# Attention and MoE block on eight cores: another order of weight chunks and cut pieces, and of the first two attention iterations

## What was changed

The chunk of the first query weights moves one place forward in the stream of chunks: latents, queries, keys instead of latents, keys, queries. Pieces are now defined per chunk by `chunk_pieces`: the latent chunk in five pieces that pair column halves, the key chunk in three, the value chunk by halves of the heads; all other chunks keep two pieces of two quarters. A product waits for the pieces that its blocks lie in. ScalarE's and VectorE's lists ahead of the loop and in iterations 0 and 1 are reordered; TensorE takes `values(3)` ahead of `queries(3)`, and turns the probabilities of iteration 2 behind them. From iteration 2 on, ScalarE cuts three pieces ahead of the exponentials where it cut two, VectorE still two. The diff, with the helpers `piece_of`, `raw_piece`, `cut_piece` and `cut` left out where they only pass the new form of a piece on:

```diff
 def weight_stream():
-    stream = [("lat", 0), ("k", 0), ("q", 0), ("q", 1), ("v", 0)]
+    stream = [("lat", 0), ("q", 0), ("k", 0), ("q", 1), ("v", 0)]
     for i in range(NG):
         stream += [("o", j) for j in PROJECTED[i][0] + PROJECTED[i][1]]
         if i + 2 < NG:
...
-BY_QUARTERS = 1
-
-
-def piece_quarters(c):
-    return 1 if c < BY_QUARTERS else 2
-
-
-
 DIRECT = 2
 CUT = [c for c, (what, i) in enumerate(STREAM) if what != "q" or i >= DIRECT]
 CUT_AT = {c: n for n, c in enumerate(CUT)}
-PIECES = [(c, q) for c in CUT for q in range(0, quarters(c), piece_quarters(c))]
-PIECE_AT = {(c, q + j): n for n, (c, q) in enumerate(PIECES) for j in range(piece_quarters(c))}
+def chunk_pieces(c):
+    whole, first, second = slice(0, QUARTER), slice(0, QUARTER // 2), slice(QUARTER // 2, QUARTER)
+    return {"lat": [((0,), first), ((1,), first), ((2, 3), first), ((0, 1), second), ((2, 3), second)],
+            "k": [((0, 2), first), ((0, 2), second), ((1, 3), whole)],
+            "v": [((0, 2), whole), ((1, 3), whole)]}.get(STREAM[c][0], [((q, q + 1), whole) for q in range(0, quarters(c), 2)])
+PIECES = [(c, *piece) for c in CUT for piece in chunk_pieces(c)]
+PIECE_AT = {(c, q, block): n for n, (c, qs, cols) in enumerate(PIECES) for q in qs
+            for block in range(cols.start // P, cols.stop // P)}
 def pieces_to(what):
-    return sum(c <= AT[what] for c, _ in PIECES)
+    return sum(c <= AT[what] for c, _, _ in PIECES)
...
-        def is_cut(c, q):
-            return cut_done, PIECE_AT[c, q] + 1
+        def is_cut(c, cols):
+            blocks = range(cols.start // P, cols.stop // P)
+            return cut_done, 1 + max(PIECE_AT[c, block // (QUARTER // P), block % (QUARTER // P)] for block in blocks)
...
                 sp.dma_start(x_in[t][:], x[t * P:(t + 1) * P]).then_inc(x_landed[t], 16)
             for c in range(len(STREAM)):
                 chunk(c)
-                if c == AT["q", 0]:
+                if c == AT["k", 0]:
                     sp.dma_start(mask[:], mask_in).then_inc(mask_landed, 16)
                 if c == AT["q", 2]:
                     sp.dma_start(w_g[:], w_gate.rearrange("p (c e) -> p c e", c=CH)).then_inc(gate_landed, 16)
...
             def weights(c, cols):
-                pe.wait_ge(*is_cut(c, cols.start // QUARTER))
+                pe.wait_ge(*is_cut(c, cols))
                 slot = CUT_AT[c] % CUT_SLOTS
                 return cut_hi[slot][:, cols], cut_lo[slot][:, cols]
...
             for i in range(NG):
                 before, behind = PROJECTED[i]
-                turn_probs(i)
+                if i != 2:
+                    turn_probs(i)
                 if i < 2:
                     late_keys(2 * i + 4)
                 for g in before:
...
                 if i + 1 < NG:
                     scores(i + 1)
                 attend(i)
+                if i == 1:
+                    values(3)
                 if i + 2 < NG:
                     queries(i + 2)
-                if i < 2:
-                    values(i + 2)
+                if i == 0:
+                    values(2)
                 for g in behind:
                     project(g, (2, 3) if g in before else range(HPG))
+                if i == 1:
+                    turn_probs(2)
                 if i + 2 < NG:
                     turn_queries(i + 2)
             project(NG - 1, range(HPG))
...
             xT_low()
             xT_low_half(0)
             xT_low_half(1)
-            cut(4)
-            latents_out(0, 1)
-            latents_out(1, 1)
+            cut(5)
+            for j in range(4):
+                latents_out(j, 1)
+            lat_low(0)
             cut(2)
-            latents_out(2, 1)
-            lat_low(0)
-            lat_low(1)
             nc.vector.tensor_scalar(x_in[0][:], x_in[0][:], mean_var[:, X0, 0:1], None,
                                     ALU.subtract).then_inc(x_centred, 1)
+            lat_low(1)
             dve.wait_ge(mask_landed, 16)
             row_max(0)
             cut(2)
             normalise_probs(0)
-            cut(2)
+            cut(1)
             v_low(0)
+            cut(1)
             v_low(1)
+            cut(1)
             for i in range(NG):
-                todo = pieces_to(TO_CUT[i]) - n_cut[0] - (i >= NG - 2)
+                todo = pieces_to(TO_CUT[i]) - n_cut[0] - (i in (0, NG - 2, NG - 1))
                 pT_low(i)
+                if i == 1:
+                    cut(1)
                 if i + 1 < NG:
                     row_max(i + 1)
-                cut(min(2, todo))
+                cut(2)
                 if i + 1 < NG:
                     normalise_probs(i + 1)
+                if i == 1:
+                    v_low(3)
                 o_low(i)
-                if i < 2:
-                    v_low(i + 2)
-                cut(todo - min(2, todo))
+                if i == 0:
+                    cut(1)
+                    v_low(2)
+                    continue
+                cut(todo - (3 if i == 1 else 2))
             n_router = [NE]
...
                     copy(lat[LAT * r:LAT * r + LAT, :, :, head * 32:head * 32 + 32], src[:, r]).then_inc(lat_act_done, 1)
             def lat_high(part):
-                act.wait_ge(lat_act_done, 10)
-                high(lat_dve_done, 6, lat_hi[part][:], lat[:, part, :, :], lat_hi_done)
+                act.wait_ge(lat_act_done, 8)
+                high(lat_dve_done, 8, lat_hi[part][:], lat[:, part, :, :], lat_hi_done)
             def k_out(g):
                 act.wait_ge(k_mm, g + 1)
...
             cut(2)
             act.wait_ge(xT_lo_done, 1)
             copy(xT_own[:], psT[:, 0, :].rearrange("p (c q) -> p c q", c=CH)).then_inc(xT_own_done, 1)
+            cut(3)
+            for j in range(4):
+                latents_out(j, 0)
+            lat_high(0)
             cut(2)
-            latents_out(0, 0)
-            latents_out(1, 0)
-            cut(2)
-            latents_out(2, 0)
-            latents_out(3, 0)
-            latents_out(3, 1)
-            lat_high(0)
-            lat_high(1)
             q_turn_out(0)
             k_out(0)
+            lat_high(1)
             k_out(1)
+            cut(1)
             k_out(2)
             k_out(3)
-            cut(2)
+            cut(1)
             exponentials(0)
+            cut(1)
             q_turn_out(1)
-            cut(2)
             v_high(0)
+            cut(1)
             v_high(1)
+            cut(1)
             for i in range(NG):
-                todo = pieces_to(TO_CUT[i]) - n_cut[0] - (i >= NG - 2)
+                todo = pieces_to(TO_CUT[i]) - n_cut[0] - (i in (0, NG - 2, NG - 1))
                 pT_high(i)
+                if i == 1:
+                    cut(1)
                 if i < 2:
                     late_k_out(2 * i + 4)
-                cut(min(2, todo))
+                cut(2 if i < 2 else 3)
                 if i + 1 < NG:
                     exponentials(i + 1)
                 o_high(i)
+                if i == 1:
+                    v_high(3)
+                    cut(1)
                 if i + 2 < NG:
                     q_out(i + 2)
-                if i < 2:
-                    v_high(i + 2)
-                cut(todo - min(2, todo))
+                if i == 0:
+                    cut(1)
+                    v_high(2)
+                else:
+                    cut(todo - (4 if i == 1 else 3))
                 if i + 2 < NG:
                     q_turn_out(i + 2)
             cut(1)
```

More of the change, by code:

```diff
@@ L242, in used_up, with piece_of, raw_piece, cut_piece @@
                     "gu": (gu_mm, i + 1), "dn": (d_mm, i + 1)}[what]
-        def is_cut(c, q):
-            return cut_done, PIECE_AT[c, q] + 1
[L247 to L251, removed]
+        def is_cut(c, cols):
+            blocks = range(cols.start // P, cols.stop // P)
+            return cut_done, 1 + max(PIECE_AT[c, block // (QUARTER // P), block % (QUARTER // P)] for block in blocks)
+        def piece_of(tile, piece):
+            _, qs, cols = piece
+            step = qs[1] - qs[0] if len(qs) > 1 else 1
+            return tile[:].rearrange("p (q k) -> p q k", k=QUARTER)[:, qs[0]:qs[-1] + 1:step, cols]
+        def raw_piece(piece):
+            return piece_of(raw[piece[0] % RAW_SLOTS], piece)
+        def cut_piece(slots, piece):
+            return piece_of(slots[CUT_AT[piece[0]] % CUT_SLOTS], piece)
         def lat_view(bank, e):
@@ L270, in chunk @@
                 if before in CUT_AT:
-                    sp.wait_ge(cut_done, sum(k <= before for k, _ in PIECES))
+                    sp.wait_ge(cut_done, sum(k <= before for k, _, _ in PIECES))
                 elif before >= 0:
@@ L604, in cut @@
             def cut(n):
-                for c, q in PIECES[n_cut[0]:n_cut[0] + n]:
+                for piece in PIECES[n_cut[0]:n_cut[0] + n]:
                     n_cut[0] += 1
                     dve.wait_ge(hi_done, n_cut[0])
```

(9 more changed lines are left out.)

## The computation

```python
x = x + layernorm(attention(layernorm(x), Wq, Wk_down, Wv_down, Wk_up, Wv_up, Wo))
x = x + layernorm(ffn(layernorm(x), gate_w, w_gate_up, w_down, shared_w_gate_up, shared_w_down))

def attention(h, ...):                 # x is (4, 256, 512); 32 heads of 128, 8 key/value heads
    q = h @ Wq.T
    lat = concat_per_head(h @ Wk_down.T, h @ Wv_down.T)     # 8 heads x 64
    k_cmp, v_cmp = split(lat, 2)
    k, v = k_cmp @ Wk_up.T, v_cmp @ Wv_up.T                 # repeated for 4 query heads each
    return softmax(causal(q @ k.T / sqrt(128))) @ v @ Wo.T
# ffn: a shared SwiGLU of width 512 plus 2 of 16 routed SwiGLU experts of width 128
```

## The kernel as it stood

| | us |
|---|---|
| time, median of 3 | 159.71 (159.68 to 159.85) |
| the profiled execution, its own time | 160.15 |
| its span (slowest core) | 158.3 |
| TensorE (PE) busy | 148.9 (94%) |
| VectorE (DVE) busy | 135.8 (86%) |
| ScalarE (ACT) busy | 114.9 (73%) |

### Its profile

How to read it: one execution, slowest core, us unless ns; L and a number is a source line. 1 busy time by engine, 2 the same in 40 slices (tenths; PEclk the granted TensorE clock), 3 DMA queues, 4 the chain that set the end, 5 groups by cost and what they waited for, 6 DMA issues and landing times.

```text
span 158.3 us, 2597 instructions; the slowest of 8 cores (157.5 to 158.3 us)
## 1 busy us (share of the span) xinstructions
PE 148.9 (94%) x882; PEld 129.0 (82%) x882; DVE 135.8 (86%) x319; ACT 114.9 (73%) x213; POOL 3.6 (2%) x12
## 2 busy tenths in 40 slices
PE   6879999999999999999999999999999999999970
PEld 6679999898888688888888888887877888888870
DVE  1866744899898999989899898998899999999864
ACT  3165865989798989888897986963765898777600
POOL 1300000000000000000000000011000000000001
PEclk9999999999999999999999999999999999999999
DMA  6999999999999999997786748473699499970001
GB/s 142 149 380 276 331 327 325 337 329 333 344 331 323 333 335 298 232 261 224 228 224 132 248 132 215 132 203 116 159 235 324 150 259 290 315 234 32 0 0 66
DMA packets 6636, 36.83 MB, mean 233 GB/s; under 512 B 864, under 2 KB 1248, under 8 KB 3040
## 3 DMA queue, kind: packets, MB, share of 16 engines
q1 hardware_dynamic: 6480, 36.54, 76.4%
q10 hardware_dynamic: 144, 0.13, 0.2%
HBM read 36.41 MB, written 0.26 MB: 232 GB/s over the span
## 4 chain that ended last, share of the span: by engine, by line
PE 78%; DMA 9%; DVE 6%; ACT 2%; SPq 1%; issue 1%; DVEq 0%; ACTq 0%
DMA raw<-w_q 9%; PE psS L322 6%; PE psS L326 6%; PE psS L323 6%; PE psQ L323 5%; PE psQ L326 5%; PE psQ L322 5%; PE psS L446 4%; PE psW L322 4%; PE psW L323 4%; PE psW L326 3%; DVE cut_lo L609 3%; PE psS L445 3%; PE psX L359 2%; PE psQ L359 2%; PE psX L384 2%
## 5 line engine op out<-in xcount | busy, mean ns | idle before, releaser
L609 DVE TENSOR_TENSOR cut_lo<-raw,cut_hi 128x1024 fp32r<-128x1024 f32 (+1 forms) x66 | 76.2, 1186 | 6.8 <-ACT cut_hi L856 6.6
L856 ACT ACTIVATE cut_hi<-raw 128x1024 fp32r<-128x1024 f32 (+1 forms) x66 | 64.8, 1031 | 1.6 <-DMA raw<-w_lat 1.5
L922 ACT ACTIVATE probs<-probs,nmax 128x128 f32<-128x128 f32 (+1 forms) x32 | 14.2, 445 | 3.4 <-DVE nmax L675 3.3
L322 PE MATMUL psS<-cut_hi,xT_hi 128*128 128x512 f32 x40 | 16.1, 402 | 0.1
L323 PE MATMUL psS<-cut_lo,xT_hi 128*128 128x512 f32 x40 | 15.8, 394 | 0.0
L326 PE MATMUL psS<-cut_hi,xT_lo 128*128 128x512 f32 x40 | 15.5, 396 | 0.0
L322 PE MATMUL psW<-cut_hi,o_hi 128*128 128x512 f32 x32 | 13.2, 411 | 0.4 <-issue 0.4
L323 PE MATMUL psW<-cut_lo,o_hi 128*128 128x512 f32 x32 | 12.6, 394 | 0.0
L338 PE MATMUL psX<-ident 128*128 128x128 f32 x66 | 9.6, 311 | 1.6 <-POOL ident L300 1.6
L856 ACT ACTIVATE hid_hi<-psT 128x256 fp32r<-128x256 f32 x10 | 3.8, 384 | 9.7 <-PE psT L569 9.7
L338 PEld LDWEIGHTS psX<-ident 128*128 128x128 f32 x66 | 9.3, 226 | 1.7 <-POOL ident L300 1.6
(11 more groups left out here) (184 smaller groups left out, 328.8 us busy)
## 6 DMA issues: line engine op xcount, KB each, us to landing
raw<-w_gu SPq DMA_DIRECT2D x10, 1024.0 KB, 6.7
raw<-w_q SPq DMA_DIRECT2D x8, 1024.0 KB, 16.7
raw<-w_o SPq DMA_DIRECT2D x8, 1024.0 KB, 12.1
raw<-w_dn SPq DMA_DIRECT2D x10, 512.0 KB, 4.7
raw<-w_lat SPq DMA_DIRECT2D x2, 512.0 KB, 8.8
raw<-w_k SPq DMA_DIRECT2D x1, 1024.0 KB, 11.5
raw<-w_v SPq DMA_DIRECT2D x1, 1024.0 KB, 19.2
x_own<-x SPq DMA_DIRECT2D x1, 256.0 KB, 3.3
```

The costliest lines, as they stand in the source:

```text
L322: nc.tensor.matmul(dst, hi_l, hi_r, start=start and n == 0, stop=False)
L609: nc.vector.tensor_tensor(cut_piece(cut_lo, c, q), raw_piece(c, q), fp(cut_piece(cut_hi, c, q)), ALU.subtract).then_inc(cut_done, 1)
L856: return nc.scalar.activation(dst, src, ACT.Copy)
L922: nc.scalar.activation(p, p, ACT.Exp, bias=nmax[:, i:i + 1], accum_out=rsum[:, i:i + 1]).then_inc(exp_done, 1)
```

## Expected

TensorE, busy 149 of 158 us, sets the end, so only its waits before 55 us can go: 0.6 + 0.6 + 0.4 + 0.2 = 1.8 us at most, less 0.5, net 1.3; likeliest 158.4 us, range 157.8 to 159.5.

## On the chip

Change in run time: -0.94%.

| | before | after |
|---|---|---|
| time, median, us | 159.75 (159.68 to 159.85, 4 runs) | 158.42 (158.29 to 158.53, 4 runs) |
| ratio to before, 95% interval | | 0.9906 [0.9886, 0.9927] |
| the profiled execution's own time, us | 160.15 | 158.38 |
| its span, us | 158.3 | 156.6 |

What follows compares the result with a forecast made beforehand.

Steps and rivals of the forecast that it cites:

- Scores of the third iteration: TensorE's 0.6 us wait for `q_turned`, behind two pieces on ScalarE, should vanish with only one ahead of the value copy.
- The first output projection: TensorE's 0.4 us wait for the fourth value half goes, since that half is now made ahead of queries(3).
- a new wait on the probabilities turned later: At turn_probs(2), now behind values and queries, TensorE would wait 0.3 to 0.6 us for VectorE's probabilities.
- VectorE ahead by less: At turn_probs(2), TensorE would be 1.4 us ahead and VectorE less, its work being the same in another order.
- First latent product: Its 1.0 us wait for the weights' cut shrinks by 0.6 us, with half-quarter first pieces on ScalarE and VectorE.
- Query weights: The direct product's 0.2 us wait for them goes, since they land second.
- the later key weights would meet the end of the direct product: At the first keys, weights land about 3 us later; their cut, behind the latents, just meets the direct product's end.

## Afterwards

### Why the prediction was right, and where two of its steps missed

The forecast was 158.4 us and the kernel took 158.42 us, 1.33 us less than before. The main cause is the one that was named: TensorE, busy for 149 us of the span, waited in four places for other engines, and three of these waits are gone and the fourth is halved, with no matmul added or removed. The largest is the wait of the third iteration's scores for their turned queries, 0.71 us. That the sum came out within 0.02 us is luck: gains that were too low in the forecast met two losses that it did not have.

**Scores of the third iteration, which waited for their turned queries (`q_turned`): forecast 0.6 us, measured 0.71 up to their start.** Right. With ScalarE's and VectorE's old order put back in the first iteration alone (on ScalarE: value copy, two pieces, then `q_turned`), the stretch from the turned probabilities to the scores went from 2.08 to 2.79 us, and the kernel took 0.9963 of the time before instead of 0.9894.

**The first output projection, which waited for the last value half: forecast 0.4 us, less 0.3 to 0.6 us for a new wait on the probabilities turned later.** The reason was right: the low part of that value half was ready at 52.08 us and the projection started at 52.19, and now nothing holds it back. The sizes were not, and the stretch from the scores of the third iteration to the turned probabilities of the fourth brought 0.59 us. The old wait cost 0.60 us, counted from start to start. The scores of the fourth iteration had a wait for their `q_turned` as well, 0.24 us, which no list of waits shows and the prediction did not have; it is gone too. And the new wait on the probabilities is 0.13 us: TensorE asked for those of the third iteration at 49.03 us, where VectorE had them at 49.04. The step that failed is "VectorE ahead by less": TensorE was done with the queries and values 1.5 us earlier than before (49.03 against 50.56) and VectorE started to scale the probabilities 1.4 us earlier (48.03 against 49.41), 0.4 us of both being the earlier landing of the weights in that profile. VectorE had lost its idle times of 0.39 and 0.26 us around the third value half, and its one piece more ahead of the row maxima in the second iteration is one piece less in the first. A second new wait, of 0.24 us, was not foreseen: the queries now come last, and TensorE waits to turn them until ScalarE has copied them, at 49.94 us behind a cut. So the new waits come to 0.37 us, within the forecast, but two thirds of it by a wait that was not named. With the whole loop of eight iterations put back on all three engines, 0.95 us of TensorE's time were lost again from the first keys to the end, and the kernel took 0.9975 of the time before.

**First latent product: forecast 0.6 us less, measured 0.48, of which 0.24 us are left once the latents are done.** Two things were mis-sized. A piece of half the length doesn't take half the time. The durations of one cut, shortest, median and longest, before and after, ScalarE and VectorE each:

```profile
L856 ACT ACTIVATE cut_hi<-raw x66: 614/1055/1076, 10.1 to 147.2; 128x1024 fp32r<-128x1024 f32 x62, 128x512 fp32r<-128x512 f32 x4
L609 DVE TENSOR_TENSOR cut_lo<-raw,cut_hi x66: 684/1218/1226, 10.8 to 150.2; 128x1024 fp32r<-128x1024 f32 x62, 128x512 fp32r<-128x512 f32 x4
```

```profile
L880 ACT ACTIVATE cut_hi<-raw x68: 400/1054/1078, 9.7 to 145.6; 128x1024 fp32r<-128x1024 f32 x61, 128x512 fp32r<-128x512 f32 x5, 128x256 fp32r<-128x256 f32 x2
L626 DVE TENSOR_TENSOR cut_lo<-raw,cut_hi x68: 419/1219/1227, 10.2 to 148.6; 128x1024 fp32r<-128x1024 f32 x61, 128x512 fp32r<-128x512 f32 x5, 128x256 fp32r<-128x256 f32 x2
```

The shortest are the first pieces: from 512 to 256 elements ScalarE goes from 614 to 400 ns and VectorE from 684 to 419 ns, together 0.48 us and not half of 1.30. The Trainium skill, "VectorE: DVE Perf Modes", section on the TRN2 errata, says that operations from SBUF pay a fixed extra per instruction. By its formula for a fp32 `tensor_tensor`, (N+151)/0.96, the estimate for 256 elements is 424 ns, and the trace has 419. And the second thing: TensorE, now earlier, waits about 0.3 us in the middle of the latents for the piece from the second half of their weights; 0.18 us of this is the landing of that half. With the latent chunk put back to whole quarters there was no such gap, the direct product came only 0.24 us later, and the kernel took 0.9912 of the time before, against 0.9894: by the times alone the split is not shown to gain at all, by the trace it gains 0.24 us.

**Query weights: forecast 0.2 us, measured 0.3 to 0.4, and needed for the rest.** The 0.2 us was the wait on one core; over the eight cores it was 0.03 to 0.57 us (0.15 to 0.69 us from the last latent matmul to the direct product, less the 0.12 us that this step takes without a wait), 0.30 in the middle, and the keys follow 0.08 us closer. With the old order of the stream but all the rest of the change, the wait grew to 0.7 us in the middle of the cores, and the kernel took 0.9954 of the time before. That the later key weights would meet the end of the direct product was right: the first keys follow it after 3.49 us, without a wait.

**What no step had.** The first attention takes 0.29 us longer, since it waits for the low part of the turned probabilities. VectorE now cuts three pieces of 1.2 us between the probabilities of the first iteration and that low part (`pT_lo`), where it cut two; the last of them ran from 33.17 to 34.39 us and `pT_lo` started right behind it, though ScalarE had the high part ready at 33.54. The loss was there in all six experiments, which all have the new lists ahead of the loop, also with the old loop and with the old stream; a kernel with the third piece put back ahead of the probabilities was not run, so this cause is read from the trace and not shown by an experiment. And ScalarE's third piece ahead in the loop costs 0.36 us at its end and brings nothing: with two pieces again, the last part of the loop took 10.20 us instead of 10.55, nothing else in the loop changed by more than 0.01 us, and the kernel took 0.9882 of the time before, against 0.9894, a difference that the times alone do not settle. The prediction put this piece at nothing: it never asked what stands behind the third piece in the last iteration, where no exponentials are left to fill the time.

Added up by stretches of TensorE, the gain is 0.53 + 0.08 in the start and 0.71 + 0.59 in the loop, less 0.29 + 0.36 and a difference of 0.03: 1.23. The gains, net of the new waits, were 1.91 us, 0.6 us more than the forecast of 1.3, and the two losses that were not foreseen took back 0.65.

### What to carry to other kernels

When one engine has hardly a gap, a change of order is worth the waits it takes away there, less those it makes, and the difference stays: 0.71 us gained at 42 us was still there at 150 us. Look at what each engine's fixed list has between the producer of a value and the copy that the busy engine waits for, and move the filler by one place; look again at what the filler now stands ahead of, and at the last iteration, where it meets other neighbours. Before a first product is made earlier, look at when the data of the second and of the next stage land: here 0.48 us at the first product was 0.24 us at the end of the latents.

### What the runs showed of the hardware that was not expected

A wait cost TensorE more here than the list of waits says. That list counts from the modelled end of the matmul ahead, and the step behind a wait is longer too: by 0.06 us for the turned probabilities and queries, by 0.11 us for the scores and for the attention with `pT_lo`. So 0.6 us in the list was 0.81 us from start to start at the scores that waited for `q_turned`, 0.4 us was 0.60 at the first output projection, and four delays of 0.24 to 0.29 us were not in the list at all.

The start varies more than the whole gain between cores and executions, with identical code ahead of it: ScalarE's first cut, which waits only for the first half of the latent weights and what precedes it, starts between 8.37 and 10.49 us over the 64 cores of eight profiles. Behind it the kernel is regular: from the first keys to the last matmul the medians of the four profiles with the same loop are 131.57 to 131.59 us. With such a start, stretches measured from a common event in the same core tell 0.1 us apart where the times of whole executions tell about 0.5.
